# A two-layer attention and expert kernel: order and ordering waits of VectorE and ScalarE in the second attention, and the shape of its softmax denominators

### Which function is being tuned?

```python
def _mha(x, y, ..., causal):                 # 16 heads of 32, x has 128 rows
    xn, yn = _ln(x, lnx_g, lnx_b), _ln(y, lny_g, lny_b)
    q, k, v = (einsum of xn / yn / yn with wq, wk, wv)
    a = softmax(q @ k.T * D ** -0.5)         # over 128 keys (causal) or 120 (context)
    if causal: a = a * mask                  # after the softmax
    x_out = x + (a @ v) @ li1_w + li1_b
    h = gelu(_ln(x_out, ln3_g, ln3_b) @ li2_w + li2_b)
    return x_out + h @ li3_w + li3_b

x = _ln(xx, ln1_g, ln1_b); x = x + _mha(x, x, ..., causal=True)
x = _ln(x, ln2_g, ln2_b);  x = x + _mha(x, ctx, ..., causal=False)
# then the router of the 64-expert FFN: layer norm, logits, softmax, top 4, slot in the expert's list
```

### What does the change do?

On TensorE the denominators of one half are made by sixteen matmuls of 128 columns in place of four of 512. Their stationary operand is `dimcol`, whose block `c` has ones in 8 of 32 columns, so that the four heads of a group land in four bands of eight partitions, accumulated in one strip; the bank is filled in 128 columns. VectorE transposes 128 columns and takes the reciprocals from there.

On ScalarE the router's two exponentials move ahead of vS, and the payload's copy behind the Gelu.

On VectorE the chains are cut into single steps that alternate with steps of other chains, and semaphores (`s_part`, `s_spread`, `s_ln`, `s_n6`, `s_choice`, `s_place`), raised by one instruction and waited for by a later one of the same engine, take the place of all drains but one. The transposition of the denominators stands behind the first step of the row maxima, the multiplication by the reciprocals (`attended`) behind the sum with li3, the logits and the positions. xnS is normalised by `scalar_tensor_tensor` in place of `tensor_scalar`.

```diff
@@ denominators(t), TensorE
-                for g in range(NG):
-                    last = mm(dbank[32 * g:32 * g + 32, :], ones32[0:t.T, :], pTb[0:t.T, g, :],
-                              start=True, stop=True)
+                for c in range(4):
+                    for g in range(NG):
+                        last = mm(dbank[32 * g:32 * g + 32, 0:P], dimcol[0:t.T, c, :],
+                                  pTb[0:t.T, g, c * P:(c + 1) * P], start=(c == 0), stop=(c == 3))
@@ half_b, ScalarE
                     af(qT[:, h.slot, :], obank[:, :], ACT.Copy).then_inc(s_q, 1)
+                if t5 and t5.a:
+                    act.wait_ge(s_v8, t5.b(1, 1))
+                    af(expl[:, :], lg[:, :], ACT.Exp, bias=nv0[:, :], accum_out=esum[:, :])
+                    af(e4[:, :], v8[:, 0:TOPK], ACT.Exp, bias=nv0[:, :]).then_inc(s_el, 1)
                 if h:
...
                     af(vS[0:h.T, h.slot, :], dbank[0:h.T, :], ACT.Copy).then_inc(s_v, 1)
+                if t2:
+                    act.wait_ge(s_li2, t2.l(1, 1))
+                    for c in range(4):
+                        last = af(hT[:, c * P:(c + 1) * P], m1[:, c * P:(c + 1) * P], ACT.Gelu,
+                                  bias=b2c[t2.a][:, c:c + 1])
+                    last.then_inc(s_gelu, 1)
                 if t5 and t5.a:
                     act.wait_ge(s_xn, t5.gb(1, 1))
                     if positive(n := t5.pair(64)):
                         act.wait_ge(s_sc1[t5.bs], n)
                     af(xpay[:, t5.bs, :, 0:P], xnS[:, t5.bs, :].unsqueeze(1).to_broadcast([P, TOPK, P]), ACT.Copy)\
                         .then_inc(s_xpay, 1)
-                    act.wait_ge(s_v8, t5.b(1, 1))
-                    af(expl[:, :], lg[:, :], ACT.Exp, bias=nv0[:, :], accum_out=esum[:, :])
-                    af(e4[:, :], v8[:, 0:TOPK], ACT.Exp, bias=nv0[:, :]).then_inc(s_el, 1)
-                if t2:
...
@@ VectorE: steps of the chains (others alike)
+            def first_rows(h):
+                s, b = h.bs, h.batch
+                dve.wait_ge(s_y0[s], h.pair(16) + 16)
+                v_.tensor_tensor(xres[:, b, :], xres[:, b, :], yb[:, s, :], ALU.add).then_inc(s_x2, 1)
+            def first_mean(h):
+                dve.wait_ge(s_ln, h.l(4, 1))
+                v_.bn_aggr(st_h[:, 6:8], st_h[:, 0:6]).then_inc(s_hvar, 1)
...
+            def denominators_T(t):
+                dve.wait_ge(s_den, t.l(1, 1))
+                v_.transpose(out=denT[:, 0:P], in_=dbank[:, 0:P]).then_inc(s_denT, 1)
             def reciprocals(t):
-                dve.wait_ge(s_den, t.l(1, 1))
-                v_.transpose(out=denT[:, :], in_=dbank[:, :]).then_inc(s_denT, 1)
...
+                dve.wait_ge(s_denT, t.l(1, 1))
+                v_.reciprocal(rd[:, :].rearrange("p (c b) -> p c b", c=4),
+                              denT[:, 0:P].rearrange("p (b c x) -> p c b x", b=4, c=4)[:, :, :, 0])\
+                    .then_inc(s_spread, 1)
+            def attended(t):
+                dve.wait_ge(s_spread, t.l(2, 2))
+                dve.wait_ge(s_val, t.l(1, 1))
+                v_.tensor_tensor(oT[:, t.slot, :], obank[:, :], rS[:, :], ALU.mult).then_inc(s_oTb, 1)
...
+            def second_part(u):
+                dve.wait_ge(s_part, u.l(2, 1))
+                v_.tensor_tensor(nm_part[1], nm_part[0], nm_upper[0], ALU.subtract).then_inc(s_part, 1)
```

More of the change, by code:

```diff
@@ L1655, in positions, with counts @@
             def positions(v):
[L1657 to L1659 removed]
+                v_.tensor_tensor(pos[:, :], m1[:, 256:256 + E1], count1[:, :], ALU.add).then_inc(s_place, 1)
+            def counts(v):
+                dve.wait_ge(s_place, v.b(3, 1))
                 v_.tensor_tensor(count1[:, :], m1[:, 256 + E1:256 + 2 * E1], count1[:, :], ALU.add)\
@@ L1697, in half_b @@
                 h2 = at(2)
+                t4, t5, t6 = (v if v and v.a else None for v in (t4, t5, t6))
                 if u:
@@ L1719, in half_b @@
                     v_.tensor_tensor(dst, m1[:, 0:P], ss[:, t3.slot, :], ALU.add).then_inc(s_sum, 1)
-                if t4 and t4.a:
-                    dve.wait_ge(s_lgps, t4.gb(1, 1))
+                if t4:
                     copy(lg[:, :], m1[:, 128:192]).then_inc(s_lg, 1)
-                if t6 and t6.a:
+                if t6:
                     positions(t6)
-                if t3:
-                    after()
-                    if t3.a:
-                        norm_stats(st_n, xres[:, t3.batch, :], s_nvar)
+                if t:
+                    attended(t)
                 if h2:
-                    first_norm(h2)
-                if t5 and t5.a:
-                    choose(t5)
-                if t6 and t6.a:
+                    if t3:
+                        dve.wait_ge(s_sum, t3.l(1, 1))
+                    first_stats(h2)
+                if t3 and t3.a:
+                    dve.wait_ge(s_sum, t3.l(1, 1))
+                    v_.bn_stats(st_n[:, 0:6], xres[:, t3.batch, :]).then_inc(s_n6, 1)
+                if t6:
+                    counts(t6)
+                if h2:
+                    first_mean(h2)
+                if t3 and t3.a:
+                    dve.wait_ge(s_n6, t3.b(1, 1))
+                    v_.bn_aggr(st_n[:, 6:8], st_n[:, 0:6]).then_inc(s_nvar, 1)
+                if t5:
+                    top(t5)
+                if t6:
+                    overflow(t6)
+                if h2:
+                    centre(h2)
+                if t5:
+                    top_index(t5)
+                if t6:
+                    slots(t6)
+                if h2:
+                    second_rows(h2)
+                if t5:
+                    one_hot(t5)
+                if t6:
                     destinations(t6)
                 if h2:
-                    second_norm(h2)
+                    second_stats(h2)
+                if t5:
+                    masks(t5)
+                if t6:
+                    overflow_weights(t6)
+                if h2:
+                    second_mean(h2)
                 if t3 and t3.a:
```

132 lines of the change are left out of this document (71 added, 61 removed).

### What does the profiler show before the change?

How to read it: one execution, slowest core, us unless ns; L and a number is a source line. 1 busy time by engine, 2 the same in 40 slices (tenths; PEclk the granted TensorE clock), 3 DMA queues, 4 the chain that set the end, 5 groups by cost and what they waited for, 6 DMA issues and landing times. The chain is left out here.

```text
span 2545.1 us, 87868 instructions
## 1 busy us (share of the span) xinstructions
PE 2252.1 (88%) x31528; PEld 1772.2 (70%) x31528; DVE 1950.9 (77%) x6038; ACT 1633.4 (64%) x3410; POOL 1534.1 (60%) x2510
## 2 busy tenths in 40 slices
PE   6999899958878999999999999999999999984755
PEld 5777677737876777777777777777777777763543
DVE  4778788756665788888888888888888888864558
ACT  4656566524544778888787787778788777763210
POOL 1555455543543577777677776776767777654456
PEclk9999999979988999999999999999999999995675
DMA  6333432112210011000000000000000000001247
GB/s 146 94 72 78 61 80 74 44 31 59 55 36 6 5 49 62 32 11 10 8 8 7 7 5 7 6 6 6 6 6 5 6 7 5 4 2 25 59 134 240
DMA packets 147867, 99.61 MB, mean 39 GB/s; under 512 B 47690, under 2 KB 129646, under 8 KB 147054
## 3 DMA queue, kind: packets, MB, share of 16 engines
q1 hardware_dynamic: 130798, 78.24, 12.4%
q0 software_dynamic: 16640, 15.76, 2.1%
HBM read 51.59 MB, written 56.80 MB: 43 GB/s over the span
## 5 line engine op out<-in xcount | busy, mean ns | idle before, releaser
L1267 POOL DMA_INDIRECT xs_d<-xpay,dest x256 | 267.4, 1045 | 138.5 <-issue 133.7
L1688 DVE TENSOR_REDUCE rdx<-core 128x16 f32<-128x1920 f32 (+1 forms) x128 | 282.8, 2209 | 54.3 <-PE core L806 54.2
L1169 POOL TENSOR_SCALAR st_h<-st_h 128x1 f32<-128x1 f32 x192 | 43.9, 229 | 354.7 <-DVE st_h L1366 354.5
L1107 ACT ACTIVATE kbd<-core 128x1024 f32<-128x1024 f32 (+1 forms) x256 | 245.8, 1011 | 8.4 <-PE core L844 8.4
L839 PE MATMUL core<-qT,pTm 32*128 32x128 f32 (+1 forms) x4096 | 194.9, 306 | 0.4 <-ACT nm3T L1093 0.4
L806 PEld LDWEIGHTS core<-pTm,qT 32*128 32x128 f32 x4096 | 125.9, 186 | 97.8 <-ACT qT L1111 93.2
L877 PE MATMUL bank<-li,shared 128*128 128x128 f32 x1024 | 147.2, 288 | 34.6 <-ACT shared L1129 34.4
L839 PEld LDWEIGHTS core<-qT,pTm 32*128 32x128 f32 (+1 forms) x4096 | 162.1, 186 | 19.2 <-issue 10.5
L1129 ACT ACT_TABLE_LOAD x128 | 164.2, 1283 | 2.2
L792 PE MATMUL bank<-yT,wk 128*128 128x128 f32 (+1 forms) x1024 | 146.4, 285 | 19.4 <-DVE denT L1627 17.1
L877 PEld LDWEIGHTS bank<-li,shared 128*128 128x128 f32 x1024 | 125.6, 193 | 50.4 <-ACT shared L1129 46.3
(11 more groups left out here) (243 smaller groups left out, 6986.0 us busy)
## 6 DMA issues: line engine op xcount, KB each, us to landing
c_d<-zeros SPq DMA_DIRECT2D x64, 256.0 KB
big<-c_d SPq DMA_DIRECT2D x64, 256.0 KB
big<-in_w SPq DMA_DIRECT2D x3, 2048.0 KB, 8.7
qT<-xs_d SPq DMA_DIRECT2D x72, 64.0 KB
vS<-xs_d SPq DMA_DIRECT2D x64, 65.0 KB, 1.9
xs_d<-zeros SPq DMA_DIRECT2D x8, 512.0 KB
yb<-y_d SPq DMA_DIRECT2D x64, 64.0 KB, 1.8
xs_d<-xpay,dest POOLq DMA_INDIRECT x256, 2.2
```

The lines of the kernel that those rows point to most:

```text
L1107: af(pTb[0:u.T, 2 * k:2 * k + 2, :], core[0:u.T, 2 * k:2 * k + 2, :], ACT.Exp, scale=SCALE).then_inc(s_pexp, 1)
L1267: g_.indirect_dma_start(out=xs1_d, out_offset=bass.IndirectOffsetOnAxis(ap=dest[:, v.bs, k:k + 1], axis=0), in_=xpay[:, v.bs, k, :], in_of ...
L1688: v_.tensor_reduce(nm_part[0], core[:, :, 0:4 * T].rearrange("p g (c t) -> p g c t", c=4), AX.X, ALU.max, negate=True)
```

### How fast was the old version?

| | |
|---|---|
| median of 3 runs | 2547.68 us (2545.48 to 2555.09) |
| profiled execution, own time | 2546.86 us |
| its span, first to last instruction | 2545.1 us |
| busy: TensorE matmul | 2252.1 us (88%) |
| busy: VectorE | 1950.9 us (77%) |
| busy: ScalarE | 1633.4 us (64%) |
| busy: GpSimd | 1534.1 us (60%) |

### What happened to the run time?

Change in run time: -3.5%.

The changed kernel takes 2463.41 us (median of 4 runs, 2458.16 to 2465.76) where the kernel before, beside it, takes 2546.58 (median of 4): 83 us less, or 0.967 of it. The ratio on record is 0.9652, 95% interval 0.9618 to 0.9687, which would be 89 us; the quotient of the medians lies inside the interval. The profiled execution took 2465.30. The forecast was 2482 (2462 to 2515).

What follows compares the result with a forecast made beforehand. TensorE, busy 88% of the span, was taken as the bound, with two holes in each pair of halves. 0.93 + 0.47 - 0.22 less 0.1 gave 1.08 us, over 60 pairs 65 us: 2482 us, range 2462 to 2515.

Steps and rivals of the forecast that it cites:

- filling and emptying: Second attention: only 60 of its 64 pairs of halves were counted, since the pipeline fills and empties.
- the pair's 1.08: Gain per pair of one cross and one causal half: 1.18 us from TensorE's holes, less 0.1.
- The Gelu ahead of the payload: ScalarE, cross half: Gelu ends 3.15 us after the scores start, so TensorE's 0.93 us hole before li3 goes.
- zS at no cost: GpSimd's zS, needed by TensorE's transposition before li3 in cross halves: taken as 0 us late, bounds 0 to 0.25.
- attended behind ss: VectorE's attended, queued behind the wait for GpSimd's ss: 1.2 to 1.4 us, no loss; as rival 2577 us, chance 0.05.
- The keys' projection: TensorE, causal half: the 0.47 us hole before this projection, ended by the denominators' transposition, goes.
- Denominators: TensorE: sixteen matmuls of 128 columns cost 0.11 us a half more than four of 512, bounds 0.01 to 0.2.
- The ties: TensorE reaches its waits for zT and the row maxima at about the time these end: 0.1 us a pair lost.
- None of it is TensorE's directly: VectorE's saving, semaphores giving 0 to some 2.5 us a half, matters for the maxima and what GpSimd waits for.
- Semaphores buy nothing: VectorE gains nothing, maxima are 0.46 us late in causal halves: 0.72 us a pair gained, 2504 us; chance 0.16.
- The payload's copy holds up ScalarE: ScalarE: copy waits for its scatter, or zT is 0.5 us late, delaying TensorE in cross halves: 2506 us; chance 0.13.
- only the name changes: TensorE waits for zS and zT as long as it waited for the Gelu: 2547 us; chance 0.06.

### Why the prediction came out as it did

**What failed is the size of the sum**, 65 us for 83, in three of its terms, with one that was wrong in kind beside them. The time outside the stage was put at nothing, and 9 to 10 us came off there. Four pairs were taken off for filling and emptying, 4.6 us that the stage does gain. And the pair's 1.08 was 1.15 (another 4 us): the denominators, put at 0.11 us a half, cost 0.015, and the keys' projection, put at 0.47, gave 0.34. The mechanism, holes of TensorE that close, was right, but only with VectorE relieved as well, which the sum did not ask for. The terms one by one:

**The Gelu ahead of the payload**: right in place and size. It ends at 3.16 (forecast 3.15), and li3 comes 0.93 earlier on the mean (4.26 to 3.33). **zS at no cost** held only with VectorE's edit: with it zS ends at 2.14 (median), on the old order it takes 0.50 and 0.35 of the 0.93 back (li3 at 3.83 and 3.68 for 3.33 in the two kernels without VectorE's edit). The 3.09 that the prediction went by came from one of the three earliest halves of 45, not from a typical one. In the term beside it, attended behind ss, the lower figure of 1.2 leaves out the overlaps (three times 0.17 and 0.71, less 0.24, is 0.98); nothing came of it.

**The keys' projection**: place right, size too large. 0.47 took the cross half's spacing of 0.06 as what is left in the causal half. What is left there is 0.16, with and without drains, so that 0.34 of a mean hole was to be had. The 0.06 of the cross half belongs to another tile shape; whether the shape makes the difference no run shows.

**Denominators**: the term that was mis-sized the other way. Sixteen matmuls of 128 columns cost 0.015 a half more than four of 512 (0.897 for 0.882 from start to start), not 0.11. The bound from the spans, 0.01, was the right one; the 0.11 came from comparing the spacings of two different groups, each of which also has what follows it in it.

**The ties**: 0.1 was forecast and 0.10 measured, at zT in cross halves.

The sum of a pair is 0.93 + 0.34 - 0.02 - 0.10 = 1.15 (23.47 to 22.32), where 1.08 was forecast (the 0.015 of the cross half is within its 0.93): the errors in the denominators and in the keys' projection, 0.19 and 0.13 a pair, nearly cancel. Over 64 pairs 1.15 is 73.6, and the stage gave 73.7 (1524.6 - 1450.9): the allowance of four pairs for filling and emptying was needless, 4.6 us; 0.07 by 60 is another 4. The last nine to ten are the missing term, outside the stage. That the pair's 1.08 lies so near to 1.15 is the luck of two errors that cancel.

**"None of it is TensorE's directly"**: the step that was wrong in kind, though it moved the sum little. VectorE's time was taken to matter for the maxima and zS alone, as if the rest were slack. A need of 17.6 in 23.47 would have left slack; it was 22.7. The list of waits before showed it, with 15.9 us as VectorE's largest wait in 800. On VectorE's old order the other two parts came to a pair of 22.66, not to the forecast 22.3; the size of a drain was right. An uncovered wait on an own semaphore was taken to cost as much as a drain: it starts 0.03 behind the end, not 0.07.

**The rivals.** *Semaphores buy nothing* would have given 2504 and did not come: the same operations in the same order take 85 us longer with drains than with semaphores of VectorE's own that other instructions cover. The rule of the Trainium skill that stands beside it in the prediction (VectorE: DVE Perf Modes, section Rules for kernel authors) says that chained operations are flushed in any case and that their number is to be cut, not that of semaphores. It puts no price on a drain that the program issues itself, and it was read too far there: what these runs price is such drains, and by them the time would not have been 2504 but 2548. *The payload's copy holds up ScalarE*: not by more than 0.10, and moving it away gained 0.04 in cross halves and lost 0.03 in causal ones. *Attended behind ss* and *only the name changes* did not come; in the list of waits after, 800 us, no matmul waits for attended, and for zS one does, 0.5 us.

### What carries over to other kernels?

Before an edit's holes are added up, work out for each other engine what it needs for one period by itself (the period less its waits in the list): a forecast below that isn't to be had unless the edit relieves that engine too, and edits whose holes are ended by the same engine must be priced together. Read what is left of a hole from a neighbour of the same kind of half and tile shape, not from the same line with another. Look at more than one period before a term is put at nothing: the half that was read had zS among its earliest. Replacing drains by semaphores, with another chain's instruction between, paid 21 to 35 us here once ScalarE's hole was closed too; by itself it gave nothing.

### What did the runs show of the hardware?

A wait on VectorE's own semaphore that another instruction covers costs little or nothing (it starts 0.02 to 0.08 ahead of the neighbour's end, medians of 72); uncovered it starts 0.03 after the end, behind a drain 0.07 to 0.09. A drain comes to an estimated 0.155 us, from the 5.3 us of a pair for 34 of them. Sixteen matmuls of 128 columns on four strips of 32, each strip accumulating four, take 0.897 us from start to start where four of 512 columns take 0.882. The payload's normalisation, costed at nothing as another form of instruction, took 1.03 us on the mean of 36 where it was 0.90 of 34; in the other kernels the new form takes 0.74 to 1.08 and the old one 0.88 to 0.93, so that what runs beside it matters and the form alone is not shown to. And a loop that no edit touches ran at another clock for part of its time: 15.6 to 86.7 us of some 111 to 128 at the lower level in the fourteen traces.
